# Key and value work of a second cross attention moved into the first layer, and its core as a TensorE loop over keys of 128 rows

## The edit

The L1 weights for keys and values are loaded in the first layer, and their bias has an fp32 row of its own. Key projections move from `ff0` into `xa0` (six tiles ahead of the query transposes, two at its end, in the place of some clock-keeping matmuls, whose result nobody reads); value projections, their quantisation, move from `xa1` into `ff0`. The split keys are turned twice, once for even and once for odd heads; in each copy GpSimd zeroes the 64 rows of the other head, so that a score matmul reads all 128 rows. Queries are repeated four times instead of three. The core's TensorE code becomes a loop with one clock-keeping matmul of 512 columns every second step, and values are turned ahead of the core.

```diff
@@ SBUF
-        KT = a.tile([NB, H // 2, P], BF16)
+        KT = [a.tile([NB, H // 2, P], BF16), KT_odd]
...
-        kf = xn
+        kf = a.tile([NB, D])
+        kr = xn
@@ xa0_pe
             weight_T_pe(pe, w_p0)
+            pe.wait_ge(sig("wkv1_loaded"), 16)
+            pe.wait_ge(sig("bias_k1_loaded"), 16)
+            keys1_pe(pe, 0, 6)
             n = tokens_T_pe(pe, xn, sig("xq_ready"), lambda t: t + 1)
...
+                    if m == STEPS0 - 2:
+                        keys1_pe(pe, 6, 7)
                     bank = ring_v.claim(pe)
-                    keep_clock(pe, bank, {0: 4, STEPS0 - 3: 3, STEPS0 - 2: 4}.get(m, 0))
+                    keep_clock(pe, bank, {0: 4, STEPS0 - 3: 3}.get(m, 0))
...
-            n = tokens_T_pe(pe, xn, sig("oq_ready"), lambda t: t + 1, (0, 0, 0, 4))
+            half_T_pe(pe, xn, sig("oq_ready"), lambda t: t + 1, 0)
+            keys1_pe(pe, 7, NB)
+            half_T_pe(pe, xn, sig("oq_ready"), lambda t: t + 1, 1)
@@ ff0_pe
-            n = tokens_T_pe(pe, xn, sig("ln_ready"), lambda t: NB + t + 1, (0, 2, 2, 3))
-            pe.wait_ge(sig("xa1_loaded"), 16 * 3)
-            keys1_pe(pe, 0, 2)
+            half_T_pe(pe, xn, sig("ln_ready"), lambda t: NB + t + 1, 0)
+            values1_pe(pe, 0)
+            half_T_pe(pe, xn, sig("ln_ready"), lambda t: NB + t + 1, 1)
             bank = ring_a.claim(pe)
-            pe.wait_ge(ring_a.evacuated, n)
+            keep_clock(pe, bank, 2)
+            pe.wait_ge(ring_a.evacuated, ids["xT", 1])
...
-            keys1_pe(pe, 2, 5)
+            values1_pe(pe, 1)
...
-            keys1_pe(pe, 5, NB)
@@ keys
         def keys1_pe(pe, t0, t1):
             for t in range(t0, t1):
-                project1_pe(pe, cT, W1kv, "L1_xattn_bk", "k1", t)
+                bank = ring_a.claim(pe)
+                for c in range(DC):
+                    pe.matmul(bank[:, 0:D], cT[:, c, t * P:(t + 1) * P], W1kv[:, c, 0:D], start=(c == 0), stop=False)
+                ids["k1", t] = ring_a.fill(pe.matmul(bank[:, 0:D], onesf[0:1, :], bias_k1[0:1, :], start=False, stop=True))
+
+        def values1_pe(pe, oc):
+            for g in range(2):
+                bank = ring_a.claim(pe)
+                for c in range(DC):
+                    mm = pe.matmul(bank, W1kv[:, c, D + oc * P:D + (oc + 1) * P], cT[:, c, g * HALF:(g + 1) * HALF],
+                                   start=(c == 0), stop=(c == DC - 1))
+                ids["vT", oc] = ring_a.fill(mm)
@@ turn_keys1
             sp.wait_ge(sig("k1_padded"), NB)
-            for t in [0, 2, 4, 6, 1, 3, 5, 7]:
-                sp.wait_ge(sig("split_by_dve" if t % 2 else "split_by_pool"), t // 2 + 1)
-                sp.dma_start_transpose(KT[:, t, :, :], k_stacks[t].rearrange("p h w d -> p (h w d)"))\
-                  .then_inc(sig("k1_turned"), 16)
+            sp.wait_ge(sig("k1_quantised"), 2)
+            for parity in range(2):
+                if parity == 1:
+                    sp.wait_ge(sig("k2_ready"), 4)
+                for t in [0, 2, 4, 6, 1, 3, 5, 7]:
+                    sp.wait_ge(sig("split_by_dve" if t % 2 else "split_by_pool"), t // 2 + 1)
+                    sp.dma_start_transpose(KT[parity][:, t, :, :], k_stacks[t].rearrange("p h w d -> p (h w d)"))\
+                      .then_inc(sig("k1_turned"), 16)
@@ keys2_pool
+            pool.wait_ge(sig("k1_turned"), 16 * 2 * NB)
+            for parity, other in enumerate((slice(64, P), slice(0, 64))):
+                pool.memset(KT[parity][other].rearrange("p t r k -> p (t r k)").bitcast(F32), 0.0).then_inc(sig("k1_masked"), 1)
+                pool.wait_ge(sig("k1_masked"), parity + 1)
@@ xa1_pe
             half_T_pe(pe, xn, *ready, 0)
-            values(0)
+            pe.wait_ge(sig("vq_ready"), DC)
+            for i in range(2):
+                bank = ring_v.claim(pe).bitcast(BF16)
+                for k in range(4):
                     for c in range(DC):
+                        kc = 4 * i + k
+                        mm = pe.transpose(bank[:, k * D + c * P:k * D + (c + 1) * P], vqT[:, c, kc * P:(kc + 1) * P], identb)
+                ring_v.fill(mm)
             half_T_pe(pe, xn, *ready, 1)
...
-            values(1)
...
-            pe.wait_ge(sig("k1_turned"), 16 * NB)
+            pe.wait_ge(sig("k1_masked"), 2)
...
-                    if c in (0, H, 2 * H):
+                    if isinstance(j, int) and c in (0, H):
                         pe.wait_ge(*q1_turned(c // H))
                     wait_step(pe, "p1_ready", n + -SCORE_PAIRS)
-                    pair, rows = c % H // 2, slice(64 * (c % 2), 64 * (c % 2) + SPLIT)
+                    pair = c % H // 2
+                    if c % 2 == 0:
+                        keep_clock(pe, psum[:, score_banks(c), :][:, 0, :], 1)
                     for g in range(2):
                         mm = pe.matmul(psum[:, score_banks(c), :][:, g, :],
-                                       QT[rows, row_tile(j, c), pair, :],
-                                       KT[rows, 4 * g:4 * g + 4, pair, :], start=True, stop=True)
+                                       QT[:, bass.ds(row_tile(j, c), 1), pair, :].rearrange("p t q -> p (t q)"),
+                                       KT[c % 2][:, 4 * g:4 * g + 4, pair, :], start=True, stop=True)
                     mm.then_inc(sig("s1_full"), 1)
-                    if isinstance(j, int) and c == TURN_V:
-                        turn_values()
...
-            for c in range(NS + LAG_V):
-                step(0, c)
+            core(pe, step, LAG_V)
@@ xa1_pool
-            for c in range(DC):
-                pool.wait_ge(sig("v_steps_ready"), c + 1)
-                chain(pool.tensor_scalar(vT[:, c, :], vT[:, c, :], inv[:, c:c + 1], MAGIC, ALU.mult, ALU.add))
-                chain.wait()
-                pool.tensor_scalar(vqT[:, c, :], vT[:, c, :], MAGIC, None, ALU.subtract).then_inc(sig("vq_ready"), 1)
-
             for n in range(NS):
```

More of the change, by code:

```diff
@@ L186, in build @@
         bias_v0 = sb("bias_v0", [D])
+        bias_k1 = sb("bias_k1", [D])
         BIASES = ["L0_xattn_bp", "L1_xattn_bq", "L1_xattn_bk", "L1_xattn_bp", "L3_xattn_bv", "L3_xattn_bo"]
@@ L227, in build @@
         W1q, W1kv, W1p = a.tile([DC, D]), a.tile([DC, 2 * D]), a.tile([DC, D])
-        bv2, sv = a.tile([DC]), a.tile([DC])
+        a.at += 2 * DC
         w1n, w2n = a.tile([6, D]), a.tile([6, D])
         k_stacks = [a.tile([H, 4, HD], BF16)]
+        bv2, sv = a.tile([DC]), a.tile([DC])
         a = Arena(arena)
+        q_stacks = a.tile([NB, H, 4, HD], BF16)
+        a.at = 6208
+        KT_odd = a.tile([NB, H // 2, P], BF16)
+        k_stacks += [a.tile([H, 4, HD], BF16) for _ in range(3)]
+        a.at = 10304
         V1, V1_pairs = a.tile([NB, D], FP16), a.tile([NB // 2, D], FP16)
         size1 = a.tile([P])
-        a.at = 6208
-        q_stacks = a.tile([NB, H, 4, HD], BF16)
-        k_stacks += [a.tile([H, 4, HD], BF16) for _ in range(3)]
         spare = Arena(vaug.rearrange("p t h d -> p (t h d)"))
@@ L241, in build @@
         a.at = 18928
-        KT = a.tile([NB, H // 2, P], BF16)
+        KT = [a.tile([NB, H // 2, P], BF16), KT_odd]
+        a.at = 18928
+        kf = a.tile([NB, D])
         qf = hT[:, 0:2, :].rearrange("p a (b d) -> p (a b) d", d=D)
-        kf = xn
+        kr = xn
         vT = hT[:, 4:6, :]
@@ L248, in build @@
         Y1 = hT[:, 4:6, :].rearrange("p a n -> p (a n)").bitcast(FP16).rearrange("p (s n) -> p s n", s=Y_SLOTS)
-        vqT = sg.rearrange("p a b -> p (a b)").bitcast(BF16).rearrange("p (a b) -> p a b", a=DC)
+        vqT = small[:, 0:T].bitcast(BF16).rearrange("p (a b) -> p a b", a=DC)
         a = Arena(arena)
@@ L372, in tokens_logits_pe, with half_T_act @@
             return mm
+        def half_T_act(act, dst, g):
+            for c in range(DC):
+                bank = ring_a.take(act)
+                ring_a.release(act.activation(dst[:, c, g * HALF:(g + 1) * HALF], bank, ACT.Copy))
         def tokens_T_act(act, dst, scale=None):
@@ L583, in xa0_pe @@
             pe.wait_ge(ring_a.evacuated, n)
+            ids["wkv0_turned"] = n
             def heads(w, x):
@@ L663, in xa0_act @@
                 weight_T_act(act, dst)
+            keys1_act(act, 0, 6)
             act.wait_ge(sig("moe_in_zeroed"), 32)
@@ L677, in xa0_act @@
                     ring_a.release(act.activation(PT0[:, m % 4, :], bank, ACT.Copy))
-            tokens_T_act(act, xT)
+            keys1_act(act, 6, 7)
+            half_T_act(act, xT, 0)
+            keys1_act(act, 7, NB)
+            half_T_act(act, xT, 1)
         def xa0_pool(pool):
@@ L796, in ff0_act @@
         def ff0_act(act):
-            tokens_T_act(act, xT)
-            keys1_act(act, 0, 2)
+            half_T_act(act, xT, 0)
+            act.wait_ge(sig("bv1_loaded"), 16)
+            values1_act(act, 0)
+            half_T_act(act, xT, 1)
             bank = ring_a.take(act)
             ring_a.release(act.activation(small[:, 0:NB * E0], bank[:, 0:NB * E0], ACT.Sigmoid))
```

(132 more changed lines are left out.)

9 lines of the change are left out of this document (1 added, 8 removed).

## The program it belongs to

```python
q = (x @ Wq + bq).reshape(1, B * N, 16, 16)
kv = (cond @ Wkv + bkv).reshape(1, -1, 2, 16, 16)
k, v = kv[:, :, 0], kv[:, :, 1]
q, k, v = [transpose(t, (0, 2, 1, 3)) for t in (q / 4, k, v)]
q = fq_sym(q, axis=-1)        # round(q / s) * s, s = max|q| / 127
k = fq_sym(k, axis=-1)
v = fq_sym(v, axis=2)         # one step per feature, over all keys
attn = fq_unsigned(softmax(q @ k.T), axis=-1)     # 255 steps
out = (attn @ v) @ Wp + bp
```

## Baseline

| | before |
|---|---|
| median of runs | 890.71 us |
| the profiled execution | 897.28 us, its span 895.5 us |
| TensorE busy | 816.1 us (91%) |
| VectorE busy | 577.0 us (64%) |
| ScalarE, GpSimd busy | 374.5 us, 358.8 us |
| mean granted clock of TensorE | 0.863 |

### Its profile

One profiled execution on the slowest core, in us unless ns is written; L12 is line 12 of the kernel. 1 busy time (PEld: TensorE's weight loads), 2 busy tenths in 40 slices (PEclk: granted clock), 3 DMA queues, 4 the chain that ended last, 5 costly groups with the idle time before them and its releaser, 6 DMA issues.

```text
span 895.5 us, 14867 instructions
## 1 busy us (share of the span) xinstructions
PE 816.1 (91%) x5343; PEld 457.8 (51%) x5343; DVE 577.0 (64%) x1252; ACT 374.5 (42%) x639; POOL 358.8 (40%) x381
## 2 busy tenths in 40 slices
PE   7899999999999599999998889889999997999984
PEld 4456775444266233333333545445559954657631
DVE  4978864298155799998997697866521126115755
ACT  3344431311003687887887253645203333341211
POOL 3333304023112577676776252201250065961335
PEclk9899999999999655555555899989999998999797
DMA  9400003013000899999999100630952153971013
GB/s 310 58 1 1 1 1 112 1 23 70 1 0 13 158 170 176 179 183 175 179 181 181 47 1 2 160 89 4 217 170 95 48 155 92 246 178 41 8 13 35
DMA packets 225696, 84.49 MB, mean 94 GB/s; under 512 B 187953, under 2 KB 223436, under 8 KB 225628
## 3 DMA queue, kind: packets, MB, share of 16 engines
q1 hardware_dynamic: 222684, 78.33, 42.0%
q0 software_dynamic: 2944, 5.25, 2.5%
HBM read 33.21 MB, written 8.40 MB: 46 GB/s over the span
## 4 chain that ended last, share of the span: by engine, by line
PE 59%; DVE 12%; DMA 8%; issue 8%; POOL 6%; ACT 4%; SPq 2%; another core or an unknown queue 0%; DVEq 0%; POOLq 0%; ACTq 0%
DMA hT<-hT 6%; PE psum L464 5%; POOL hT L1122 5%; PE psum L1035 4%; PE psum L634 3%; PE psum L1614 3%; PE psum L616 3%; PE psum L503 3%; PE psum L1288 2%; PE psum L468 2%; DVE cx L2232 2%; PE psum L1846 2%; PE psum L930 2%; SPq L2274 2%; PE psum L444 2%
## 5 line engine op out<-in xcount | busy, mean ns | idle before, releaser
L1165 DVE TENSOR_SCALAR_CACHE_REDUCE psum<-psum,arena 128x1024 f32<-128x1024 f32 x128 | 164.9, 1292 | 13.0 <-PE psum L1035 10.6
L1099 ACT ACTIVATE arena<-psum,am 128x1024 f32<-128x1024 f32 x128 | 142.5, 1113 | 38.8 <-DVE psum L1165 23.1
L1122 POOL TENSOR_SCALAR hT<-arena 128x1024 f16<-128x1024 f32 x128 | 134.6, 1052 | 55.4 <-ACT arena L1099 36.2
L1035 PE MATMUL psum<-arena 48*128 48x512 bf16 x256 | 128.9, 612 | 12.4 <-ACT arena L1099 11.6
L326 POOL TENSOR_TENSOR rstd<-ve,neg_half 128x1 f32<-128x1 f32 x64 | 39.3, 618 | 229.5 <-DVE ve L316 229.2
L1051 PEld LDWEIGHTS psum<-arena,hT 128*128 128x128 f16 x512 | 44.3, 104 | 112.1 <-issue 82.0
L1051 PE MATMUL psum<-arena,hT 128*128 128x16 f16 x512 | 55.9, 180 | 9.8 <-DMA hT<-hT 6.2
L1052 PE MATMUL psum<-arena,m 128*128 128x16 f16 x512 | 53.1, 174 | 0.0
L1053 PE MATMUL psum<-arena,hT 128*128 128x16 f16 x512 | 53.0, 174 | 0.0
L686 POOL TENSOR_TENSOR arena<-arena,mask 128x1024 f32<-128x1024 f32 x16 | 30.0, 1898 | 51.5 <-PE psum L616 51.5
L1052 PEld LDWEIGHTS psum<-arena,m 128*128 128x128 f16 x512 | 45.8, 107 | 0.0
(11 more groups left out here) (398 smaller groups left out, 1710.8 us busy)
## 6 DMA issues: line engine op xcount, KB each, us to landing
hT<-in_L_ffn_expert_masks SPq DMA_DIRECT2D x32, 256.0 KB
arena<-in_L_ffn_w_gate SPq DMA_DIRECT2D x2, 1408.0 KB
arena<-in_L_ffn_w_up SPq DMA_DIRECT2D x2, 1408.0 KB
arena<-in_L_ffn_w_down SPq DMA_DIRECT2D x2, 1408.0 KB
moe_in<-xT SPq DMA_DIRECT2D x2, 1024.0 KB, 6.9
hT<-hT SPq DMA_TRANSPOSE x128, 3.4
hT<-moe_in SPq DMA_DIRECT2D x4, 512.0 KB, 5.5
moe_out<-arena SPq DMA_DIRECT2D x16, 128.0 KB, 1.7
```

Source lines behind the costliest of these rows:

```text
L1035: mm = pe.matmul(psum[:, score_banks(c), :][:, g, :], QT[rows, row_tile(j, c), pair, :], KT[rows, 4 * g:4 * g + 4, pair, :], start=True, s ...
L1099: act.activation(PE1[:, c % 2, :], psum[:, score_banks(c), :].rearrange("p a b -> p (a b)"), ACT.Exp, scale=-1.0, bias=am[:, bass.ds(n, 1) ...
L1122: pool.tensor_scalar(Y1[:, n % Y_SLOTS, :], PE1[:, n % 2, :], 255.0, 1024.0, ALU.mult, ALU.add)\
L1165: dve.tensor_scalar(s, s, size1[:, bass.ds(n, 1)], None, ALU.mult, ALU.min, accum_out=am[:, bass.ds(n, 1)])\
```

## A guess before measuring

In the attention core no engine was taken to lead by much, with TensorE nearly full at clock 0.50. Terms +7.9 +1 -4.2 -9 -3 -1.5 summed to -8.8, about 882 us, range 866 to 901.

## On the chip

New time over old: 0.9896, so faster.

| | before | after |
|---|---|---|
| median, 20 runs each | 890.17 us (883.30 to 902.74) | 882.59 us (874.24 to 888.66) |
| the profiled execution | 897.28 us, span 895.5 | 877.00 us, span 875.3 |
| mean granted clock of TensorE | 0.863 | 0.949 |
| TensorE busy | 816.1 us | 774.8 us |

The ratio after to before is 0.9896, with a 95% interval of 0.9869 to 0.9922: the kernel became about 1% faster, within the 2% that counts as the same. The ratio is taken over the executions that count as fast and stands for 9.3 us, while the medians of all 20 differ by 7.6 us. The forecast was 882 us.

A forecast was written before the change was run, and what follows sets the result against it.

The forecast's parts named there:

- Keys in the first attention: First attention: six key tiles cost 10.1 us against an idle gap of 2.25, +7.9; the last two tiles +1.
- First feed-forward: First feed-forward: key tiles and a weight wait, 11.4 us, go; two value products of 3.6 us come in; -4.2.
- The key term: First feed-forward: eight key tiles, spaced 1.27 us, leave it, besides a 1.27 us wait for weights; 11.4 us together.
- The mis-sized term: First feed-forward: two value products of 3.6 us each come in, judged by a measured 3.70 us.
- Start of the core: Second attention's core: value product, quantisation and turning leave, only queries gate the start; step 8 some 9 us earlier.
- Inside the core: Core steps: if full rows and filler bring the clock to 1.0, score columns halve and VectorE sets the pace; -3.
- The transposes behind the core: Behind the second attention's core: the transposes there were counted as a gain of 1.5 us.
- the DMA turns still stall: Core: DMA turns continue to stall, a reason to take only -3 of the 10.6 us ceiling.
- The 10.6 us that VectorE waited for TensorE: Core, 128 score steps: these waits, of VectorE's 13.0 us in all, were the ceiling of the gain there.
- The way to the other side: Core: clock stays 0.50, filler adds 27 us, partly hidden; total about 904 us; no separate chance, slower by over 2% 0.11.

## Looking back

### Why the forecast held, and where its terms were off

The kernel went from 890.17 to 882.59 us, ratio 0.9896 (0.9869 to 0.9922); 882 was forecast, by a sum of -8.8 us. The main cause of the gain is the start of the second attention's core: step 8 of 128 comes 8.0 us sooner after the hidden layer of the first feed-forward (129.6 us against 137.7), as the value projections, their quantisation on GpSimd and their turning on TensorE stand ahead of it no more. With that work alone put back, step 8 came 8.5 us later again. The work isn't free where it went: there the feed-forward grew by 4.8 us, so 3.7 us are left net, the largest single part. The core itself gave 2.1 to 2.9 us more, and the keys at most 0.5.

Totals don't confirm this. Kernels with one part put back (the values, the keys, score matmuls on 48 rows with TensorE's core unrolled, or no clock-keeping matmul in the core) had medians of 881.6 to 882.4 us, none above the changed kernel, while single executions of the changed kernel spread over 14 us; each of the four also carries a small edit in the last layer whose own cost was not measured. The attribution rests on landmarks in TensorE's timeline, in one trace of each kernel.

- Keys in the first attention, forecast +8.9 us (six tiles of 1.69 against a gap of 2.25, and +1 for two more). Before and after differ by 5.7, but with the keys alone put back the stretch was 8.2 us shorter, 7.2 of it ahead of the query projection and 1.0 behind its start. The size was right. The profiled execution of before had lost 2.4 us there, as its clock fell to 0.64 after the gap; the kernel with the keys put back had a gap of 1.47 us and lost none. Whether the loss is usual in the kernel before is open.
- First feed-forward, forecast -4.2 us, measured -5.8. The key term was near enough, 8.7 us for 10.2, with the wait for weights apart. The mis-sized term is the value work: 7.2 us were counted, 4.8 measured. The second product took 3.4 us; the first added only 1.4, since it stands where TensorE waited for token tiles and ran clock-keeping matmuls (whose result nobody reads).
- Start of the core, forecast -9 us for step 8, measured -8.0. Right in mechanism and nearly in size. VectorE's first step came 4.7 us sooner after the hidden layer, and the rest came in the next eight steps, where the first value matmul waits 3.3 us no more for VectorE's copy of the turned values.
- Inside the core, forecast -3, measured -2.2 from step 8 to the transposes. VectorE went from step 8 to the last in 170.9 us and not 173.9, the 3 us of the forecast, but the last value matmul ended 8.8 us behind it and not 7.9: TensorE waited there for the last DMA turns (the transposes of each step's softmax weights). The clock did not reach 1.0 but 0.86 on average. Against the kernel with 48 rows, no clock-keeping matmul and TensorE unrolled (clock 0.50) the core with what follows it is 2.9 us shorter, where the same core spreads over 186.6 to 189.1 us.
- The transposes behind the core, forecast -1.5, measured +0.1 (4.2 and 4.3 us). This step was wrong. It took the raised clock to last behind the core, but from 480 to 490 us, as TensorE waited for the last turns, the granted clock was 0.51, and the 16 transposes took 3.54 us against 3.44 before. In the first attention of the changed kernel 16 such transposes took 1.97 us at full clock.
- That the turns hold the core back was put as "the DMA turns still stall". Halving each turn brought the step from 1.46 to 1.37 us and the kernel to 872.8 us, 9.8 less; 8.1 of this lie between step 8 and the projection, a larger effect than the clock's. The 10.6 us that VectorE waited for TensorE were no store to draw on: they rose to 14.4 with a faster TensorE, and fell with lighter turns (12.4 to 6.6 us from 310 to 470 us).
- The way to the other side, a clock that stays at 0.50 with a filler on top, did not come. Full rows alone lifted it to 0.67, in the steps that are unrolled as well as in the loop.

The Trainium skill, page "TensorE: Matmul & The Clock Gate", Part 1, says that the gate's setting depends on how busy TensorE has been. Busy time as the profile counts it does not decide here: with 48 rows TensorE was busy for 133 of 140 us and stayed at 0.50, with 128 rows for 112 of 140 and was granted 0.67.

That the total came within 1 us of the forecast is in part luck, as the errors of the terms offset each other: the keys and values came out better than forecast, the start of the core and what follows it worse. What stays open is how the 2.9 us divide between clock, loop and rows; the kernel with 48 rows changed all three, and a TensorE loop with 48 rows wasn't tried.

### What to carry to other kernels

Work moved out of the start of a pipelined stage shows its gain at that start: count it up to the first step that runs at the steady pace, and count it again where it lands, less the waits and fillers that it replaces there. Count also behind the stage: what a faster engine gains in the steps can be lost while the slower ones of the ring finish. In a ring of engines the wait that a profile names for the busiest engine may come from further back; follow it round the ring (VectorE for TensorE for ScalarE for GpSimd for the DMA turn) before taking it for a gain. Landmarks told apart 4 to 8 us in single stretches where totals spread over 14.

### What the runs showed of the hardware

- In this core the granted clock followed the rows filled, not the busy time: 0.50 with 48 of 128 rows (133 of 140 us busy), 0.67 with 128 rows, half of the keys' rows being zeroed (112 of 140), 0.86 with 128 rows and a clock-keeping matmul of 512 columns every second step (108 of 140).
- Over the 120 steps behind step 8 a granted clock of 0.86 and not 0.50 gave 2.9 us with whole turns, rows and loop included, and 0.91 and not 0.50 gave 1.5 us with half turns. Halving the turns gave 8.1 us. With whole turns the DMA engines were full by the profile: a mean busy share of 1.06 at 184 GB/s, with a turn of 256 KB every 1.46 us; with half turns it was 0.50 at 97 GB/s. The Trainium skill, page "DMA: Bandwidth & Descriptors", section "Latency and other measured facts", states 261 GB/s for a DMA transpose with a non-contiguous middle dimension; the turns of this core did not reach it, and the measured 184 GB/s is what holds for them.
- An idle gap of 2.25 us on TensorE was followed by a mean clock of 0.64 over 34 to 40 us in one execution; one of 1.47 us at the same place in another kernel was followed by 1.00.
